# Mask added by VectorE's fused minimum in local attention, its output product in two parts, and grouped h in halves

**Trace summary.** One profiled execution on the slowest core, in us unless ns is written; L12 is line 12 of the kernel. 1 busy time (PEld: TensorE's weight loads), 2 busy tenths in 40 slices (PEclk: granted clock), 3 DMA queues, 4 the chain that ended last, 5 costly groups with the idle time before them and its releaser, 6 DMA issues. The chain is left out here.

```text
span 2488.2 us, 42548 instructions
## 1 busy us (share of the span) xinstructions
PE 2216.1 (89%) x13592; PEld 1644.7 (66%) x13593; DVE 1240.7 (50%) x2762; ACT 1048.2 (42%) x2555; POOL 500.8 (20%) x492
## 2 busy tenths in 40 slices
PE   7997399669898999899898998999999499889998
PEld 4664398534565784466685664679999356568887
DVE  4664300379876328876424674200000466567764
ACT  1664133214565524376532664224444046553332
POOL 2000200310122430122551000130000510054443
PEclk9999699789999999999999999999999799999999
DMA  6672142110000000000005541023331735100001
GB/s 194 177 224 84 48 170 103 39 43 0 26 0 15 26 17 0 19 7 0 16 1 131 133 100 75 22 94 108 108 108 37 185 95 129 33 28 20 26 26 35
DMA packets 88508, 168.22 MB, mean 68 GB/s; under 512 B 15232, under 2 KB 70368, under 8 KB 78784
## 3 DMA queue, kind: packets, MB, share of 16 engines
q1 hardware_dynamic: 73840, 145.14, 19.4%
q0 software_dynamic: 4608, 12.59, 1.7%
q10 hardware_dynamic: 9936, 8.89, 1.3%
HBM read 114.43 MB, written 51.77 MB: 67 GB/s over the span
## 5 line engine op out<-in xcount | busy, mean ns | idle before, releaser
L1090 DVE TENSOR_REDUCE xa_mx<-ps 128x2 f32<-128x512 f32 x384 | 246.9, 686 | 79.9 <-PE ps L820 77.8
L1006 ACT ACTIVATE xn_tok<-ps 128x512 f32<-128x512 f32 x384 | 211.0, 603 | 52.6 <-PE ps L828 51.0
L142 PE MATMUL ps<-ones 128*128 128x384 f32 (+1 forms) x432 | 157.5, 492 | 58.3 <-DMA xn_tok<-rows_out,rows_back 21.4
L2249 PE MATMUL ps<-lo_w,lp_hs 128*128 128x512 f32 x384 | 175.1, 607 | 4.4 <-ACT lp_hs L2296 2.8
L820 PE MATMUL ps<-xa_ks,xa_qs 48*128 48x256 f32 (+1 forms) x768 | 156.1, 318 | 23.6 <-DVE xa_mx L1090 9.4
L820 PEld LDWEIGHTS ps<-xa_ks,xa_qs 48*128 48x128 f32 (+1 forms) x768 | 105.9, 189 | 93.7 <-DVE xa_mx L1090 55.2
L1600 ACT ACTIVATE xn_T<-ps,ex_b 128x128 f32<-128x128 f32 x296 | 108.7, 367 | 132.8 <-PE ps L1554 112.5
L142 PEld LDWEIGHTS ps<-ones 128*128 128x128 f32 x432 | 87.4, 224 | 99.4 <-issue 42.0
L828 PE MATMUL ps<-xa_qs,xa_ks 49*128 49x256 f32 (+1 forms) x768 | 150.0, 316 | 1.9 <-ACT xn_tok L1006 1.9
L1629 DVE TENSOR_TENSOR room<-ps,ex_b 128x256 f32 x37 | 15.7, 425 | 256.8 <-PE ps L1561 250.0
L1554 PEld LDWEIGHTS ps<-xn_T,ex_w 128*128 128x128 f32 x1184 | 139.6, 194 | 4.4 <-issue 2.6
(11 more groups left out here) (383 smaller groups left out, 5018.3 us busy)
## 6 DMA issues: line engine op xcount, KB each, us to landing
xa_ks<-x_keys SPq DMA_DIRECT2D x144, 128.0 KB
xa_qs<-x_queries SPq DMA_DIRECT2D x144, 128.0 KB, 3.8
ex_w<-in_L0f_w_dram SPq DMA_DIRECT2D x16, 1024.0 KB, 7.1
ex_w<-in_L2f_w_dram SPq DMA_DIRECT2D x16, 1024.0 KB, 6.8
x_keys<-xa_khl SPq DMA_DIRECT2D x24, 512.0 KB, 4.4
x_queries<-xa_qhl SPq DMA_DIRECT2D x24, 512.0 KB, 3.0
ex_stage<-rows_in ACTq DMA_DIRECT2D x60, 128.0 KB, 2.1
ge_w<-in_L3f_w_dram SPq DMA_DIRECT2D x16, 384.0 KB, 3.0
```

The source lines that it names most:

```text
L142: self.nc.tensor.matmul(self.ps[:, bank, 0:wide * P], self.ones[:], self.ones[:].unsqueeze(1).to_broadcast([P, wide, P]), start=True, stop ...
L1006: nc.scalar.activation(pT[:, h % SLOTS].rearrange("p k q -> p (k q)"), c.ps[:, S_BANK + (HEADS * b + n) % 3], ACT.Exp).then_inc(exped.sem, 1)
L1090: nc.vector.tensor_reduce(mx[:, half, :, col], c.ps[:, M_BANK + h % 2].rearrange("p (t n) -> p t n", t=2), AX_X, ALU.max).then_inc(max_put ...
L2249: ins = nc.tensor.matmul(c.ps[:, 3 * tt + n, :], hs[:, k, tt * P:(tt + 1) * P], wqkv[:, k, n * INNER:(n + 1) * INNER], start=(k == 0), sto ...
```

**Old kernel.**

| what | value |
|---|---|
| time, median of 3 runs | 2494.08 us (2489.32 to 2496.0) |
| profiled execution | 2490.06 us, span 2488.2 us, mean granted clock 0.953 |
| busy: PE, DVE, ACT, POOL | 2216.1, 1240.7, 1048.2, 500.8 us |
| mask matmuls (L2424), x128 | 32.2 us busy, mean 334 ns |
| maxima (L2554), x256 | 73.4 us busy, mean 349 ns |
| negations (L2557), x64 | 20.7 us busy, mean 324 ns |
| exponentials (L2500), x256, and the reads of their sums, x256 | 105.6 and 58.6 us busy |
| output additions (L2585), 128x256, from PSUM, x32 | mean 418 ns in the first weighing |
| grouped: PE idle ahead of L1914 until POOL's hl (L1967) | 23.5 us in 18 waits |

**Reference program.**

```python
sim = jnp.einsum('bhwid,bhwjd->bhwij', bq, bk)
mask = (i < j) | (i > j + WINDOW) | (j == -1)
sim = jnp.where(mask, -jnp.finfo(sim.dtype).max, sim)
attn = jax.nn.softmax(sim, axis=-1)
out = jnp.einsum('bhwij,bhwjd->bhwid', attn, bv)
...
x = x + o @ wo
```

```python
for e in range(E):
    g = xf @ w_gate[e].T
    u = xf @ w_up[e].T
    y_e = jax.nn.silu(g) * u @ w_down[e].T
    out = out + combine[:, e:e + 1] * y_e
```

**Modification.** The mask matmuls go: TensorE's scores start their own accumulation. VectorE's maxima and negations become one fused instruction per block, which adds score and mask, multiplies the sum by -1, writes it to SBUF (a free part of `xn_T`) and reduces its minimum, which is the negated maximum; the mask and the score are no longer summed in PSUM. ScalarE takes the exponential of that SBUF copy with scale -1. A score bank is free when VectorE has read it. The output product runs as two halves inside steps 1 and 2 of the next sample, in bank 6 of its own; VectorE's adds and statistics follow in steps 1 to 3, and VectorE's sample loop is written out. In the grouped layer, the multiply, the rounding and the subtraction of h each become two instructions of 256 columns, and the down product starts on the first half.

```diff
@@ grouped_layer
+    HALVES = (slice(0, GROUP // 2), slice(GROUP // 2, GROUP))
...
-                    pe.wait_ge(*h_rest(n + 1))
+                    pe.wait_ge(*h_rest(2 * n + 1))
...
                     for tt in range(TPG):
+                        if tt == TPG // 2:
+                            pe.wait_ge(*h_rest(2 * n + 2))
...
-                    act.wait_ge(*h_put(n + 1))
                     act.wait_ge(*y_done(TPG * (n - 1)))
-                    nc.scalar.copy(hh[:, g % 2], h[:, g % 2]).then_inc(h_lead.sem, 1)
+                    for half, cols in enumerate(HALVES):
+                        act.wait_ge(*h_put(2 * n + half + 1))
+                        nc.scalar.copy(hh[:, g % 2, cols], h[:, g % 2, cols]).then_inc(h_lead.sem, 1)
...
-                    pool.wait_ge(*h_lead(e * NG + g + 1))
-                    nc.gpsimd.tensor_tensor(hl[:, g % 2], h[:, g % 2], hh[:, g % 2].bitcast(F32), ALU.subtract
-                                            ).then_inc(h_rest.sem, 1)
+                    for half, cols in enumerate(HALVES):
+                        pool.wait_ge(*h_lead(2 * (e * NG + g) + half + 1))
+                        nc.gpsimd.tensor_tensor(hl[:, g % 2, cols], h[:, g % 2, cols], hh[:, g % 2, cols].bitcast(F32),
+                                                ALU.subtract).then_inc(h_rest.sem, 1)
...
-                nc.vector.tensor_tensor(h[:, g % 2], sg[:, g % 2], c.ps[:, 2 * (g % 2) + 1, :], ALU.mult
-                                        ).then_inc(h_put.sem, 1)
+                for cols in HALVES:
+                    nc.vector.tensor_tensor(h[:, g % 2, cols], sg[:, g % 2, cols], c.ps[:, 2 * (g % 2) + 1, cols],
+                                            ALU.mult).then_inc(h_put.sem, 1)
@@ local_weighing
+        sc = c.xT[:, 1, 0:AHEAD * 3 * WIN].rearrange("p (h n) -> p h n", h=AHEAD)
...
             def score(i, hc):
                 pe.wait_ge(*q_staged(HC * i + hc + 1))
-                pe.wait_ge(*exped(LH * i + 2 * hc + 2 - AHEAD))
+                pe.wait_ge(*negated(LH * i + 2 * hc + 2 - AHEAD))
                 banks = [c.ps[:, 1 + (2 * hc + j) % AHEAD, :] for j in range(2)]
-                for j in range(2):
-                    nc.tensor.matmul(banks[j][:, 0:3 * WIN], identb[:], maskb[:], start=True, stop=False)
...
-            def output(i):
+            def output(i, qt):
+
                 pe.wait_ge(*o_put(2 * i + 2))
-                for qt in range(2):
-                    for hc in range(HC):
-                        ins = nc.tensor.matmul(c.ps[:, 5, qt * D:(qt + 1) * D], ot[:, hc, qt * P:(qt + 1) * P],
-                                               wo[:, hc], start=(hc == 0), stop=(hc == HC - 1))
+                pe.wait_ge(*added(2 * i + qt))
+                for hc in range(HC):
+                    ins = nc.tensor.matmul(c.ps[:, 6, qt * D:(qt + 1) * D], ot[:, hc, qt * P:(qt + 1) * P],
+                                           wo[:, hc], start=(hc == 0), stop=(hc == HC - 1))
                 ins.then_inc(y_done.sem, 1)
...
+                if last is not None and hc:
+                    output(last, hc - 1)
                 if hc:
                     weigh(i, hc - 1)
...
             def sequence(i, more):
-                for hc in range(1, HC):
-                    step(i, hc, more)
-                if more:
-                    step(i + 1, 0, True, i)
-                else:
-                    weigh(i, HC - 1)
-                output(i)
+                step(i, 3)
+                for hc in range(3):
+                    step(i + 1, hc, more or hc < 2, i)
...
             def weights(i, hc):
-                act.wait_ge(*negated(HC * i + hc + 1))
                 act.wait_ge(*p_turned(LH * i + 2 * hc + 2 - AHEAD))
                 for h in (2 * hc, 2 * hc + 1):
+                    act.wait_ge(*negated(LH * i + h + 1))
                     for n, (lo, hi) in enumerate(SPLIT):
-                        ins = nc.scalar.activation(pr[:, h % AHEAD, lo:hi], c.ps[:, 1 + h % AHEAD, lo:hi], ACT.Exp,
-                                                   bias=nm[:, h, n:n + 1], accum_out=rs[:, h, n:n + 1])
+                        ins = nc.scalar.activation(pr[:, h % AHEAD, lo:hi], sc[:, h % AHEAD, lo:hi], ACT.Exp,
+                                                   bias=nm[:, h, n:n + 1], scale=-1.0, accum_out=rs[:, h, n:n + 1])
...
                     for n, (lo, hi) in enumerate(SPLIT):
-                        ins = nc.vector.tensor_reduce(mx[:, h, n:n + 1], c.ps[:, 1 + h % AHEAD, lo:hi], AX_X, ALU.max)
-                ins.then_inc(topped.sem, 1)
-                dve.wait_ge(*topped(HC * i + hc + 1))
-                nc.vector.tensor_scalar(nm[:, pair], mx[:, pair], -1.0, None, ALU.mult).then_inc(negated.sem, 1)
+                        ins = nc.vector.tensor_tensor_reduce(
+                            sc[:, h % AHEAD, lo:hi], c.ps[:, 1 + h % AHEAD, lo:hi], mask[:, lo:hi], -1.0, 2 * HUGE,
+                            ALU.add, ALU.min, nm[:, h, n:n + 1])
+                    ins.then_inc(negated.sem, 1)
...
+            def add(i, qt):
+                zt = z[:, ds(2 * i + qt, 1)].squeeze(1)
+                dve.wait_ge(*y_done(2 * i + qt + 1))
+                nc.vector.tensor_tensor(zt, zt, c.ps[:, 6, qt * D:(qt + 1) * D], ALU.add
+                                        ).then_inc(added.sem, 1)
...
+                if i and hc > 1:
+                    measure(i - 1, hc - 2)
+                if i and hc in (1, 2):
+                    add(i - 1, hc - 1)
```

More of the change, by code:

```diff
@@ L1889, in rise @@
                 n = e * NG + g
-                pe.wait_ge(*h_put(n - 1))
+                pe.wait_ge(*h_put(2 * (n - 1)))
                 pe.wait_ge(*w_rest(e + 1))
@@ L1930, in gate @@
                 act.wait_ge(*h_done(n + 1))
-                act.wait_ge(*h_put(n - 1))
+                act.wait_ge(*h_put(2 * (n - 1)))
                 nc.scalar.activation(sg[:, g % 2], c.ps[:, 2 * (g % 2), :], ACT.Silu).then_inc(gated.sem, 1)
@@ L1975, in _ @@
             experts(pool, expert)
-            pool.wait_ge(*h_rest(NG * E3))
+            pool.wait_ge(*h_rest(2 * NG * E3))
         @block.vector
@@ L1982, in multiply @@
                 dve.wait_ge(*gated(n + 1))
-                dve.wait_ge(*h_rest(n - 1))
-                nc.vector.tensor_tensor(h[:, g % 2], sg[:, g % 2], c.ps[:, 2 * (g % 2) + 1, :], ALU.mult
-                                        ).then_inc(h_put.sem, 1)
+                dve.wait_ge(*h_rest(2 * (n - 1)))
+                for cols in HALVES:
+                    nc.vector.tensor_tensor(h[:, g % 2, cols], sg[:, g % 2, cols], c.ps[:, 2 * (g % 2) + 1, cols],
+                                            ALU.mult).then_inc(h_put.sem, 1)
             def expert(e, par, more, parks):
@@ L2033, in grouped_layer @@
         sgn.spent(E3)
-    for sgn in (h_done, gated, h_put, h_lead, h_rest):
+    for sgn in (h_done, gated):
         sgn.spent(NG * E3)
+    for sgn in (h_put, h_lead, h_rest):
+        sgn.spent(2 * NG * E3)
     y_done.spent(TPG * NG * E3)
@@ L2377, in local_weighing @@
     nc, ctx, dram = c.nc, ExitStack(), c.dram
-    names = ("output_weights_in", "dve_pair", "q_staged", "v_staged", "scored", "max_put", "max_negated", "exped", "inverted",
+    names = ("output_weights_in", "q_staged", "v_staged", "scored", "max_negated", "exped", "inverted",
              "p_normed", "p_turned", "p_put", "weighed", "o_put", "y_done", "y_added")
-    (loaded, pair_s, q_staged, v_staged, scored, topped, negated, exped, inverted, p_normed, p_turned, p_put,
+    (loaded, q_staged, v_staged, scored, negated, exped, inverted, p_normed, p_turned, p_put,
      weighed, o_put, y_done, added) = (c.sig(n) for n in names)
@@ L2386, in sb @@
             return c.sb("lw_" + name, shape, dt, ctx)
-        maskb, identb = sb("maskb", [P, 3 * WIN], BF16), sb("identb", [P, P], BF16)
         qst, kst = sb("q", [P, HC, S]), sb("k", [P, HC, S])
         pr, pT = sb("p", [P, AHEAD, 3 * WIN]), sb("pT", [P, 2, 3 * WIN])
-        mx, nm, rs = sb("mx", [P, LH, 2]), sb("nm", [P, LH, 2]), sb("rs", [P, LH, 2])
+        nm, rs = sb("nm", [P, LH, 2]), sb("rs", [P, LH, 2])
         rec, ot = sb("rec", [P, LH, 2]), sb("ot", [P, HC, S])
         vst = c.xT[:, 0, 0:2 * INNER].rearrange("p (t n) -> p t n", t=2)
+        sc = c.xT[:, 1, 0:AHEAD * 3 * WIN].rearrange("p (h n) -> p h n", h=AHEAD)
         block = ctx.enter_context(nc.Block(no_gpsimd_drain=True))
@@ L2416, in _ @@
             c.keep_busy(2, 0)
-            pe.wait_ge(*pair_s(2))
             def score(i, hc):
                 pe.wait_ge(*q_staged(HC * i + hc + 1))
-                pe.wait_ge(*exped(LH * i + 2 * hc + 2 - AHEAD))
+                pe.wait_ge(*negated(LH * i + 2 * hc + 2 - AHEAD))
                 banks = [c.ps[:, 1 + (2 * hc + j) % AHEAD, :] for j in range(2)]
-                for j in range(2):
-                    nc.tensor.matmul(banks[j][:, 0:3 * WIN], identb[:], maskb[:], start=True, stop=False)
```

(69 more changed lines are left out.)

**Estimate beforehand.** The prediction took TensorE to bound local weighing and each group of the grouped layer. From 2494 us it took off 36, 32 for the local part and 4 for the halves of h: 2458 us, range 2438 to 2480.

**Effect.** New time over old: 0.9866, so faster.

| | time, us | ratio to before, 95% interval |
|---|---|---|
| before | 2494.98 (2489.32 to 2496.0, 4 runs) | |
| after | 2459.86 (2459.11 to 2464.93, 4 runs) | 0.9866 [0.9848, 0.9884] |

The change saves 35.1 us. In the profiled executions the span falls from 2488.2 to 2458.0 us, and it falls where the change acts. From the transfer that opens a weighing to VectorE's first instruction behind it the first weighing takes 121.5 us (663.7 to 785.2) after 135.8 (660.8 to 796.6), the second 121.4 us after 135.2: 28.1 us together.

A forecast was written before the change was run, and what follows sets the result against it.

The forecast's parts named there:

- The gain of the local part: Local weighing: mask matmuls off TensorE and the output product in two parts save 2.0 us a sample, 32 us over 16.
- the new place of the output product: Local weighing: output product keeps 3.72 us of TensorE time in two parts, returning part of 0.87 us idle a sample.
- ScalarE, named as the engine that takes back some of the gain: Local steps without an output part: ScalarE's weights and copies nearly match TensorE's remaining work, turning some gain into waits; unsized.
- The single term: Local weighing, VectorE: each of 256 fused instructions estimated at 0.42 us, from its 128x256 addition from PSUM.
- The way to a slower kernel: Local weighing: fused minimum takes 0.7 us or more, VectorE bounds at about 17 us a sample, 2512 us; slower, chance 0.05.
- The halves of h: Grouped layer: multiply, rounding and subtraction by halves let TensorE start sooner, saving 4 us after added fixed costs.
- The waits for GpSimd's rest: Grouped layer: the few waits, costing 23.5 us in all, where the halves' earlier start would count.
- TensorE was to start some 1 us sooner at the end: Grouped layer: with multiply, rounding and subtraction by halves, TensorE can start some 1 us sooner, counting at the end.

**Why the prediction was right, and where its split was off.**

The forecast was 2458 us with a range of 2438 to 2480; the kernel takes 2459.86. The main cause of the 35.1 us is TensorE's time in local attention, the engine that bounds that stage: the mask matmuls are gone from it, and the output product stands where it no longer leaves TensorE waiting. In one sample of the first weighing TensorE's busy time falls from 15.05 to 13.77 us and its idle time from 0.72 to 0.04. With the mask matmuls put back as work without use, everything else as changed but h whole, the kernel took 2481.83 us, against 2462.67 without them: 19.2 us are TensorE's time for the mask. That the total came out within 2 us is in part luck, as errors in the terms cancelled.

- **The gain of the local part, forecast at 2.0 us a sample and 32 us in all.** Measured: 1.96 us a sample in the traces (15.77 to 13.81), 28.1 us over the two whole weighings, and 32.0 us by the run with the grouped layer left as it was, whose interval reaches from 19 to 34 us.
- **Its terms were mis-sized, and the errors cancelled.** The forecast counted 1.68 us a sample for the mask (27 us) and let the new place of the output product bring only part of 0.87 us of idle time, less what ScalarE would take back; that leaves 0.32 us a sample, 5 us, beside the mask. Measured in a sample: 1.28 us of TensorE's busy time and 0.68 us of its idle time. The 0.42 us from the start of a step's mask matmuls to the start of its scores was taken for their cost; without them a step without waits is only 0.33 us shorter, as the first score then begins 0.80 us behind the transposes, where the mask matmul began 0.72 us behind them. By the runs the new place alone was worth 10.4 us and the mask's time, in that order, 19.2 us. The forecast also treated the parts as terms that add up. They don't: the fused minimum without the new order saved 7.5 us of the 27.
- **ScalarE, named as the engine that takes back some of the gain.** In the changed kernel this step of the forecast failed: TensorE is idle for 0.04 us of a sample's 13.81, so ScalarE takes back next to nothing. It holds where the output product stays whole. There, while the product ran (3.72 us), ScalarE finished its exponentials and then idled for 4.28 us with no new weights to copy; behind it, it worked without a gap and TensorE waited 0.90 us a sample for its copies. When ScalarE's exponentials were shortened in the kernel with the fused minimum alone, 15.6 us came back, in the kernel before only 7.6. In two parts, the output product gives ScalarE its time in the steps where it is short.
- **VectorE, forecast to need about 12 us a sample and to stay below TensorE.** It came out so: it works 11.25 us in a sample of 13.81, after 11.79 before. The single term was a little large: the fused minimum was taken for an addition at 0.42 us in each shape, but takes 0.42 us on 256 columns and 0.29 on 128. The way to a slower kernel, 0.7 us an instruction, did not come near. The Trainium skill, "VectorE: DVE Perf Modes", in its perf-mode tier table, gives an f32 reduction and a two-operand operation the same rate with an operand in PSUM; the trace agrees (419 ns fused, 415 ns the plain maximum, on 256 columns).
- **The halves of h, forecast at 4 us.** This term was too large. The grouped layer's stretch is 4.0 us shorter in the traces, but 2.5 us of that is TensorE's busy time for the same matmuls, at a granted clock of 0.99 after 0.97. TensorE's idle time there is 18.7 us with halves and 19.7 to 22.2 in seven traces with h whole: 1 to 3.5 us less. By the run times it is 2.8 us, which their spread does not settle. Two steps were mis-sized. The waits for GpSimd's rest, put at 23.5 us, count most waits twice, for the matmul (11.2 us) and for its weight load (12.3 us); TensorE's matmuls waited 11.2 us before and 9.3 after (10.7 to 13.0 in the seven traces). And TensorE was to start some 1 us sooner at the end, but started 0.28 us sooner, behind the second half and not on the first.

**What to carry to other kernels.**

Work taken off the busiest engine gave little back here while another engine was nearly as long in the same steps. A long block of one engine's work makes the others idle now and bind later: the order of the work (10.4 us alone) and the work itself (7.5 us alone) were worth 32.0 us together. So look at a stage step by step: with the mask gone and the output product whole, ScalarE was busy for 72% of a sample (11.09 of 15.37 us), but without a gap for 8.57 us of it. And the time from one instruction's start to the next need not be what taking the first away gives back: 0.42 us of mask matmuls gave 0.33. Before a stretch's difference between two traces is put down to a change, the granted clock and the busy time for the same work have to be compared.

**What the runs showed of the hardware.**

VectorE's fused add and minimum from PSUM, with a mask operand from SBUF and its result written to SBUF, took as long as the plain maximum (286 and 419 ns against 284 and 415). A read of the accumulator of 82 ns follows, which starts together with the next fused instruction (both at 703.32), so that it adds little:

```profile
703.10 0.29 DVE L2557 CUSTOM_DVE_ANT_0 xn_T<-ps,la_mask 128x128 f32<-128x128 f32 x1 [0.90 <-PE ps L2434]
...
703.32 0.08 DVE L2557 DVE_READ_ACCUMULATOR2_ANT lw_nm<- 128x1 f32 x1
703.32 0.42 DVE L2557 CUSTOM_DVE_ANT_0 xn_T<-ps,la_mask 128x256 f32<-128x256 f32 x1
```

The Trainium skill, "VectorE: DVE Perf Modes", in the section on two Vector instructions with no wait between them, says that an operation that also writes out its accumulator is two instructions; the trace shows the second as a row of its own.

ScalarE's exponential became only little slower when it read SBUF, with a scale of -1, instead of PSUM: 407 against 391 ns on 128 columns, 505 against 497 on 256, and its reads of the sums fell from 229 to 200 ns. The Trainium skill, "VectorE: DVE Perf Modes", in its section on the TRN2 errata, has ScalarE at 224 cycles fixed from SBUF and 172 from PSUM, at 1.2 GHz; that makes an estimate of 43 ns more for each. The trace shows 16 and 8, and the measurement decides.

GpSimd's subtraction of 256 columns took 742 ns in the median and that of 512 columns 1292, so that cutting it in two costs 0.19 us of GpSimd's time for each round. GpSimd was idle enough to give it: with halves it was busy for 139.0 of the grouped layer's 290.8 us.
